# Cross attention: scores per group of 32 rows, bank pairs in a ring of three, and 1024 columns per operation

**Trace summary.** How to read it: one execution, slowest core, us unless ns; L and a number is a source line. 1 busy time by engine, 2 the same in 40 slices (tenths; PEclk the granted TensorE clock), 3 DMA queues, 4 the chain that set the end, 5 groups by cost and what they waited for, 6 DMA issues and landing times. The chain is left out here.

```text
span 1180.7 us, 16557 instructions
## 1 busy us (share of the span) xinstructions
PE 1056.1 (89%) x5276; PEld 826.6 (70%) x5276; DVE 716.5 (61%) x1651; ACT 536.5 (45%) x1396; POOL 502.8 (43%) x582
## 2 busy tenths in 40 slices
PE   8779999999699996899999987779999998978995
PEld 3458888888555553677777765568877877866784
DVE  2687685845487874577787566646276276273434
ACT  3235555566366664222222333545555555544324
POOL 1445343423200101346877764668187186283000
PEclk9999999999799998999999998979999999999998
DMA  7000000000300000566341201000000002000001
GB/s 246 1 0 2 2 1 1 1 1 2 101 1 1 1 1 18 132 200 189 94 112 54 72 1 72 1 0 1 1 1 2 1 1 107 4 1 1 1 1 36
DMA packets 37454, 43.22 MB, mean 37 GB/s; under 512 B 20373, under 2 KB 31574, under 8 KB 36728
## 3 DMA queue, kind: packets, MB, share of 16 engines
q1 hardware_dynamic: 37368, 42.16, 12.0%
HBM read 40.98 MB, written 1.18 MB: 36 GB/s over the span
## 5 line engine op out<-in xcount | busy, mean ns | idle before, releaser
L700 POOL TENSOR_SCALAR L_prob<-L_prob,L_rinv 128x128 f32<-128x128 f32 (+1 forms) x256 | 110.0, 443 | 189.9 <-DVE L_rinv L601 189.0
L460 ACT ACTIVATE L_prob<-bank,L_nmx 128x128 f32<-128x128 f32 (+1 forms) x256 | 105.0, 419 | 27.8 <-DVE L_nmx L597 27.6
L276 PE MATMUL bank<-w_hi,L_xh 128*128 128x512 f32 x192 | 90.9, 474 | 18.0 <-DVE L_xl L524 12.4
L1076 ACT ACTIVATE M_silu<-bank 128x512 f32<-128x512 f32 x52 | 31.1, 598 | 161.7 <-PE bank L1047 161.7
L1095 POOL TENSOR_TENSOR M_silu_w<-M_silu,M_spread 128x512 f32<-128x512 f32 x48 | 65.5, 1365 | 67.8 <-issue 29.4
L695 POOL TENSOR_TENSOR L_q_rot<-L_t_cos,L_t_sin 128x512 f32<-128x512 f32 x40 | 51.2, 1280 | 97.7 <-DVEq L573 97.7
L499 ACT ACTIVATE L_probT<-bank 128x384 f32<-128x384 f32 x128 | 62.5, 488 | 65.7 <-PE bank L338 63.4
L928 DVE TENSOR_REDUCE X_mx<-bank 128x2 f32<-128x512 f32 x128 | 80.2, 682 | 19.6 <-PE bank L858 19.6
L338 PE MATMUL bank<-ident,L_prob 128*128 128x128 f32 x384 | 65.4, 280 | 25.9 <-POOL L_prob L700 25.9
L909 ACT ACTIVATE X_probT<-bank 128x512 f32<-128x512 f32 x128 | 68.2, 606 | 37.3 <-PE bank L867 37.1
L276 PE MATMUL bank<-w_lo,L_xh 128*128 128x512 f32 x192 | 78.8, 410 | 0.0
(11 more groups left out here) (305 smaller groups left out, 2903.9 us busy)
## 6 DMA issues: line engine op xcount, KB each, us to landing
M_spread<-comb_rows SPq DMA_DIRECT2D x16, 384.0 KB, 3.6
wA<-in_L_attn_w_qkv SPq DMA_DIRECT2D x4, 1280.0 KB, 11.6
M_spread<-comb_rows SPq DMA_DIRECT2D x16, 256.0 KB, 5.2
raw_g<-in_L_ffn_wg SPq DMA_DIRECT2D x16, 192.0 KB, 3.2
raw_u<-in_L_ffn_wu SPq DMA_DIRECT2D x16, 192.0 KB, 3.9
raw_d<-in_L_ffn_wd SPq DMA_DIRECT2D x8, 384.0 KB, 5.0
ffn_raw<-in_L_ffn_W SPq DMA_DIRECT2D x3, 1024.0 KB, 7.5
wA<-in_L_attn_Wq SPq DMA_DIRECT2D x4, 512.0 KB, 7.8
```

The costliest lines, as they stand in the source:

```text
L276: m = pe.matmul(b_proj[u % 2][:, :], x[:, kc, i * P:(i + 1) * P], ww, start=(kc == 0 and z == 0), stop=(kc == KC - 1 and z == 2))
L460: m = act.activation(prob[:, n % 3, c0:c1], b_score[n % 2][:, c0:c1], ACT.Exp, bias=nmx[:, n % 4, i:i + 1], scale=-1.0, accum_out=rsum[:, ...
L700: m = pool.tensor_scalar(prob[:, n % 3, c0:c1], prob[:, n % 3, c0:c1], rinv[:, n % 4, i:i + 1], 1.0, ALU.mult, ALU.mult)
```

**Timings so far.**

- median of 3 runs: 1180.95 us (1179.84 to 1184.26)
- profiled execution, its own time: 1182.51 us
- its span: 1180.7 us
- busy over the span: TensorE 1056.1, VectorE 716.5, ScalarE 536.5, GpSimd 502.8 us
- the stage's maxima reductions: first start 319.0, last start 443.8 us
- mean granted TensorE clock: 0.969

**Computes.**

```python
B, T, C = 4, 256, 256            # x: [4, 256, 256]; ctx_512 has 64 columns = 8 key/value heads of 8
def _L0_xattn_ref(q, k, v):
    NUM_Q_HEADS, NUM_KV_HEADS = 32, 8
    D, G = E // H, H // KV       # D = 8, G = 4 query heads for each key head
    scores = jnp.einsum('bkgsd,bktd->bkgst', qh, kh) / math.sqrt(D)
    weights = jax.nn.softmax(scores, axis=-1)
    out = jnp.einsum('bkgst,bktd->bkgsd', weights, vh)

x = _layernorm(x + _L0_attn_ref(x, ...))
x = _layernorm(x + _L0_xattn_ref(x, ctx_512, ctx_512))     # the stage of the change
x = _layernorm(x + _L0_ffn_ref(x, ...))                    # mixture of experts, and then layer 1
```

**Modification.** Keys are copied without the mask, and each head is contracted over its own 32 rows: the maxima of two heads and two query tiles are four matmuls of 256 columns, the scores of two heads two matmuls of 512. The six banks become three pairs; a fill takes a whole pair, and VectorE and ScalarE read 1024 columns in one operation (the keys use 256 of a pair). The copy of the accumulators moves from VectorE to ScalarE, the high-part cast from VectorE to GpSimd, and GpSimd clears only 8 of 32 columns of the stack. PSUM becomes one tensor, of which the banks are views.

```diff
-    RING, FILLS = 6, {"queries_shifted": 2, "keys": 1, "queries": 2, "scores": 2, "maxima": 2, "outputs": 2}
+    RING, FILLS = 3, ("queries_shifted", "keys", "queries", "scores", "maxima", "outputs")
...
-        kT = sb("kT", [P, 3, J, T], F32R)
+        kT = sb("kT", [P, 3, T], F32R)
...
+        pair = [cm.psum[:, 2 * s:2 * s + 2, :] for s in range(RING)]
+        acc = cm.psum[:, 6:8, :]
+        heads = lambda j: slice(SW * j, SW * (j + 1))
...
+        def scores_of(k):
+            return k // 4, k // 2 % 2, k % 2
...
-                        for h in range(2):
-                            to = wait_free(pe, kind, u, k, h)
-                            pe.matmul(to[:, :], qT[:, u % 2, g * T + i * P:g * T + (i + 1) * P],
-                                      kT[:, u % 3, 2 * h:2 * h + 2, :].rearrange("p j t -> p (j t)"),
-                                      start=True, stop=True).then_inc(filled[turn[kind, u, k, h][0]], 1)
+                        g, jp = k // 2, k % 2
+                        for i in range(TPB):
+                            for z in range(2):
+                                h = heads(2 * jp + z)
+                                m = pe.matmul(to[:, z, i * T:(i + 1) * T], qT[h, u % 2, g * T + i * P:g * T + (i + 1) * P],
+                                              kT[h, u % 3, :], start=True, stop=True, skip_group_check=True)
                     elif kind == "scores":
-                        for h in range(2):
-                            to = wait_free(pe, kind, u, k, h)
-                            pe.matmul(to[:, :], kT[:, u % 3, j, c * P:(c + 1) * P],
-                                      qTs[:, u % 2, h * 512:(h + 1) * 512], start=True, stop=True)                              .then_inc(filled[turn[kind, u, k, h][0]], 1)
+                        c, q, jp = scores_of(k)
+                        for z in range(2):
+                            h = heads(2 * jp + z)
+                            m = pe.matmul(to[:, z, :], kT[h, u % 3, c * P:(c + 1) * P],
+                                          qTs[h, u % 2, q * 512:(q + 1) * 512], start=True, stop=True)
...
-                        for j in range(J):
-                            m = act.activation(kT[:, u % 3, j, :], src[:, 0:T], ACT.Copy,
-                                               scale=cm.headmask[:, j:j + 1])
+                        act.activation(kT[:, u % 3, :], src[:, 0, 0:T], ACT.Copy).then_inc(read[turn[kind, u, k][0]], 1)
...
-                            act.activation(probT[:, k, h * 512:(h + 1) * 512], src[:, :], ACT.Exp, scale=scale)                               .then_inc(read[turn[kind, u, k, h][0]], 1)
+                        act.activation(probT[:, J * c + 2 * jp:J * c + 2 * jp + 2, q * 512:(q + 1) * 512], src, ACT.Exp,
+                                       scale=scale).then_inc(read[turn[kind, u, k][0]], 1)
+                    elif kind == "values" and k == 1:
+                        act.wait_ge(summed, 2 * u + 2)
+                        act.activation(outT[:, u % 2, :].rearrange("p (s n) -> p s n", s=2), acc, ACT.Copy)\
+                           .then_inc(outT_ready, 1)
...
-                            dve.tensor_reduce(mx[:, u % 2, i, g, 2 * h:2 * h + 2],
-                                              src[:, :].rearrange("p (j t) -> p j t", j=2), AX, ALU.max)                               .then_inc(read[turn[kind, u, k, h][0]], 1)
+                        dve.tensor_reduce(mx[:, u % 2, :, g, 2 * jp:2 * jp + 2].rearrange("p i j -> p j i"),
+                                          src.rearrange("p j (i t) -> p j i t", i=TPB), AX, ALU.max)\
+                           .then_inc(read[turn[kind, u, k][0]], 1)
...
-                            if half == 0 and b + 1 < B:
-                                high(b + 1)
-                    elif kind == "values" and k == 1:
-                        dve.wait_ge(summed, 2 * u + 2)
-                        for h in range(2):
-                            m = dve.tensor_copy(outT[:, u % 2, h * 512:(h + 1) * 512], acc[h][:, :])
-                        m.then_inc(outT_ready, 1)
...
-                        pool.memset(qstack[:, b], 0.0).then_inc(stack_zero, 1)
+                        pown.up(pool.memset(qstack[:, b, :, :, :, 3 * D:SW], 0.0))
...
+                    v = pown.up(pool.tensor_copy(x_hi[:, :, :], X[:, TPB * b:TPB * (b + 1), :]))
```

More of the change, by code:

```diff
@@ L719, in cross_attention_stage @@
 def cross_attention_stage(nc, cm, kstack, vstack, prefetch, pad):
-    X, bank, ident = cm.X, cm.bank, cm.ident
+    X, ident = cm.X, cm.ident
     G, D, J, SW = 4, 8, 4, 32
@@ L756, in cross_attention_stage @@
                 order.append(("values", u - 1, 0))
-    RING, FILLS = 6, {"queries_shifted": 2, "keys": 1, "queries": 2, "scores": 2, "maxima": 2, "outputs": 2}
-    turn, n_fill = {}, 0
+    RING, FILLS = 3, ("queries_shifted", "keys", "queries", "scores", "maxima", "outputs")
+    turn = {}
     for item in order:
-        for h in range(FILLS.get(item[0], 0)):
-            turn[item + (h,)] = (n_fill % RING, n_fill // RING)
-            n_fill += 1
+        if item[0] in FILLS:
+            turn[item] = (len(turn) % RING, len(turn) // RING)
     with ExitStack() as ctx:
@@ L779, in cross_attention_stage @@
         mx = sb("mx", [P, 2, TPB, G, J])
-        rden = sb("rden", [P, 2, G, J])
+        rden = sb("rden", [P, 2, G * J])
         att = sb("att", [P, 2, TPB, C])
         ln = LayerNorm(sb, sem)
[L784 to L787, removed]
+        filled = [sem(f"pair_filled{s}") for s in range(RING)]
+        read = [sem(f"pair_read{s}") for s in range(RING)]
         stack_ready = sem("stack_ready")
@@ L792, in cross_attention_stage @@
         vown = Count(sem("vector_own"))
-        acc = (bank[6], bank[7])
-        tile_of = lambda k: (k // G, k % G)
-        chunk_of = lambda k: (k // J, k % J)
+        pown = Count(sem("pool_own"))
+        pair = [cm.psum[:, 2 * s:2 * s + 2, :] for s in range(RING)]
[3 more added lines that the diff above has]
+            return k // 4, k // 2 % 2, k % 2
         def wait_filled(eng, *fill):
@@ L801, in wait_filled @@
             eng.wait_ge(filled[s], r + 1)
-            return bank[s]
+            return pair[s]
         def wait_free(eng, *fill):
@@ L814, in wait_read @@
             for k in ks:
-                for h in range(FILLS[kind]):
-                    s, r = turn[kind, u, k, h]
-                    last[s] = r + 1
+                s, r = turn[kind, u, k]
+                last[s] = r + 1
             for s, r in last.items():
@@ L830, in _ @@
                     b, half = u // 2, u % 2
[L831 to L837, removed]
+                    if kind in FILLS:
@@ L838, in _ @@
                         if kind == "queries":
                             pe.wait_ge(stack_ready, b + 1)
-                        else:
+                        elif kind == "queries_shifted":
                             pe.wait_ge(maxima_in, u + 1)
-                        for h in range(2):
-                            to = wait_free(pe, kind, u, k, h)
[L844 to L853, removed]
+                        elif kind == "maxima" and k == 0:
@@ L854, in _ @@
                             wait_read(pe, "keys", u, [0])
                             wait_read(pe, "queries", u, [0])
-                        for h in range(2):
-                            to = wait_free(pe, kind, u, k, h)
-                            pe.matmul(to[:, :], qT[:, u % 2, g * T + i * P:g * T + (i + 1) * P],
-                                      kT[:, u % 3, 2 * h:2 * h + 2, :].rearrange("p j t -> p (j t)"),
-                                      start=True, stop=True).then_inc(filled[turn[kind, u, k, h][0]], 1)
-                    elif kind == "scores":
-                        c, j = chunk_of(k)
-                        if k == 0:
-                            wait_read(pe, "queries_shifted", u, [0])
-                        for h in range(2):
-                            to = wait_free(pe, kind, u, k, h)
-                            pe.matmul(to[:, :], kT[:, u % 3, j, c * P:(c + 1) * P],
-                                      qTs[:, u % 2, h * 512:(h + 1) * 512], start=True, stop=True)                              .then_inc(filled[turn[kind, u, k, h][0]], 1)
+                        elif kind == "scores" and k == 0:
+                            wait_read(pe, "queries_shifted", u, [0])
+                        elif kind == "outputs":
+                            pe.wait_ge(outT_ready, u + 1)
@@ new lines, in _ @@
+                        to = wait_free(pe, kind, u, k)
+                    if kind == "keys":
+                        for i in range(TPB):
+                            m = pe.transpose(to[:, 0, i * P:(i + 1) * P],
+                                             kstack[:, TPB * b + i, half * P:(half + 1) * P], ident[:, :])
+                    elif kind in ("queries", "queries_shifted"):
+                        for g in range(G):
```

(89 more changed lines are left out.)

**Predicted.** No single engine was taken to fill the 16.9 us cross-attention unit; 11.6 us of work plus 2.9 of handovers gives 14.5, saving 2.4 in about seven units, 17 us, plus some 2 us elsewhere: 1162 us, range 1150 to 1176.

**Effect.** Run time went up by 1.3%.

The changed kernel took 1196.84 us (median of 4 runs, 1196.5 to 1202.18) against 1182.61 us for the kernel before in the same comparison: a ratio of 1.0132, 95% interval 1.0102 to 1.0163. It is slower by 1.3%, where 1162 us, 1.7% faster, had been forecast.

What follows compares the result with a forecast made beforehand.

Steps and rivals of the forecast that it cites:

- the period then becomes 11.6 plus the same 2.9, 14.5 us: Cross-attention unit: ScalarE's 11.6 us of work plus unchanged 2.9 us of ring handovers gives 14.5 us, 2.4 saved a unit.
- the forecast's 16.9: Cross-attention before the change: one unit, half a batch's heads, starts every 16.9 us, from value blocks at 373.08 and 440.78.
- Row groups overlap: TensorE in cross-attention: if matmuls in different row groups overlap in pairs, scores and maxima fall from 7.5 to about 4 us.
- The savings on VectorE and ScalarE: Cross-attention work per unit: VectorE falls from about 14 us to 11.5, ScalarE from 12.4 to about 11.6.
- The rival that was named: Cross-attention: row groups don't overlap, three-pair ring lengthens handovers; half a microsecond more a unit gives 1185 us; slower: chance 0.06.

**Why the prediction was wrong.**

**The main cause.** The change hands PSUM over two banks at a time. With the row groups taken back out, so that TensorE's clock stayed at 1.00, the rest of the change still took 1191.2 us, 1.0% over the kernel before. A kernel of six single banks that waited for both banks of a step before its first matmul took 1191.0 us, and the same kernel waiting for and finishing each bank by itself took 1179.1 us: 11.9 us for the handover, 10.0 of them in this stage, with ratios to the kernel before of 1.0070 (1.0048 to 1.0091) and 0.9973 (0.9951 to 0.9995). The two differ in nothing else; how much is due to the wait and how much to the order in which the banks are finished was not separated.

**The second cause** is the clock. With the 32-row matmuls the mean granted clock from 340 to 440 us was 0.85, against 1.00, and what their overlap saves at full clock went into stretches at half clock. With the bank-by-bank handover the row groups took 7.9 us more than 128 rows (1187.0 against 1179.1), with six banks waited for by twos 9.6 more (1200.6 against 1191.0; ratios 1.0182 and 1.0070).

In the whole change the two causes hardly add up. In the traces, one for each kernel, the cross-attention stage takes 156.1 us before, and 154.7 with 128 rows and bank-by-bank handover. It takes 165.9 with three pairs and 128 rows, 166.2 with 32 rows and bank-by-bank handover, and 167.4 with both. Either is enough for nearly the whole loss, so taking out only one of them wins back 1.2 to 1.5 us in these traces. (With six banks waited for by twos they do nearly add: 164.7 with 128 rows and 174.9 with 32.) That the handover is put first rests on the medians: six single banks handed over one by one in place of the pairs brought the whole change from 1196.8 to 1187.0 us (ratios 1.0132 and 1.0046, intervals apart), 128 rows only to 1191.2 (1.0101, intervals overlapping).

**The step that failed** was "the period then becomes 11.6 plus the same 2.9, 14.5 us". The forecast summed up each engine's work in a unit, took the busiest engine, and added the handover time that the kernel before showed. Only the work was cut. In the changed kernel a unit at full clock takes 16.7 us, not 14.5: handover is not a constant but the part that the change made worse. With bank-by-bank handover and 32 rows it takes 15.2 us, so 1.5 of the missing 2.2 us are the paired handover; where the other 0.7 goes was not traced. One term that the forecast put at nothing is the change between 32-row matmuls and transposes of 128 rows, which takes 0.42 us where a step of 32-row matmuls takes 0.23. TensorE takes its work in order, so while it waits for the second bank it can't fill the first, which is free; and in the changed kernel VectorE and ScalarE get nothing until both banks are filled. VectorE lost about 14 us of work in the stage (10.3 of copies, 3.7 of reductions) and gained 28 us of idle time (19.6 to 47.4) ahead of its reductions.

**The premise that the clock would stay** was not stated. All sizes were taken at full clock. Where the clock is halved, the same half of a unit takes 13.5 us instead of 9.3. With such stretches in it the mean unit is 18.4 us, 1.3 more than the 17.1 of before (the forecast's 16.9 was a mean of four other units).

**Row groups overlap:** right. In the changed kernel at full clock the four maxima matmuls of a step take 0.23 us up to the next 32-row weight load (395.04 to 395.27 us in its trace), where the same four at 128 rows take 0.46 (395.67 to 396.13). The forecast unit of 14.5 us is nearly that of another kernel, one that hands over single banks at full clock (15.2).

**The savings on VectorE and ScalarE:** right in size and worth little. Their work in the changed kernel adds up to about 12.0 and 11.7 us a unit (busy times of the stage over eight units), against 11.5 and 11.6 forecast. A reduction of 1024 columns takes 1.22 us against 1.29 for two of 512, as in these rows of the kernel before and of the changed one:

```profile
368.97 1.29 DVE L928 TENSOR_REDUCE X_mx<-bank 128x2 f32<-128x512 f32 x2 [0.60 <-PE bank L858]
399.22 1.22 DVE L909 TENSOR_REDUCE X_mx<-psum 128x4 f32<-128x1024 f32 x1
```

Moving the accumulator copy to ScalarE and the cast to GpSimd is harmless: with these moves, 128 rows and single banks the kernel took 1179.1 us, a ratio of 0.9973 (0.9951 to 0.9995), with units of 17.2 us against 17.1 before. VectorE had about 1.7 us a unit less to do there and the unit was no shorter, so VectorE was not what the units waited for.

**The rival that was named** had the right side with half of the reason: it said that row groups would not overlap, and also that the ring of three pairs would lengthen each handover. The second half was the main cause, though not through the number of slots: with 128 rows, six banks waited for by twos cost the same as three pairs (1191.0 and 1191.2 us). Its price, half a microsecond a unit, was too low: in the kernels with 128 rows the paired handover cost 1.2 us a unit (18.4 against 17.2).

How far the clock costs time within the whole change is less certain: 1.0132 with 32 rows and 1.0101 with 128 overlap in their intervals. Which property of the 32-row matmuls the clock follows was not isolated; added 128-row matmuls did not raise it (0.79), but they also brought in about 0.2 us at each switch of rows and took 1236.6 us. The last 2.6 of the 14.0 us lie behind this stage, where both kernels do the same work; the ten kernels that were profiled take 709.7 to 717.1 us there, so 2.6 us is within their spread.

**What to carry to other kernels.**

Where several engines pass buffers round and none is saturated, the sum of each engine's work does not give the time: look at what an in-order engine holds back while it waits. Merging two buffers into one operation saved 0.07 us of VectorE time for each pair here, and handing them over together cost 12 us of the kernel's time; wait for each buffer just before it is filled, and finish it before the next. Where two causes cost the same time, undoing one of them can show little: undo both, and each alone. Before matmuls are shrunk to row groups, ask whether TensorE's clock will stay, and read the granted clock of the stage first when the result is in.

**What the runs showed of the hardware.**

- The granted clock fell with 32-row matmuls at a busy share at which it stayed up with 128 rows. With 32 rows, bank by bank, it dropped to 0.50 near 379 us after 16 us in which TensorE was busy for 14.4 (90%); with 128 rows and pairs it stayed at 1.00 from 340 to 440 us at 87.8%, and with the copy back on VectorE at 85.5%, with gaps of 1.47 us. The Trainium skill, page "TensorE: Matmul & The Clock Gate", Part 1, says that the clock depends on how busy the array has been. Here the share of time in which matmuls ran does not predict it: from 340 to 440 us it fell in all the kernels with 32-row matmuls and in none of those without. Nor did unbroken work bring it back at once: with 32 rows, bank by bank, it stayed at 0.50 from 418 to 436 us with matmuls running for 17.96 of the 18 us. Which property of these matmuls it follows is not shown.
- After the idle stretch ahead of the stage the clock returned at about 323 us in the kernel before and between 344 and 346 us in the changed one, during a block of value matmuls of 128 rows (342.80 us, 3.29 long).
- A switch between 128-row and 32-row matmuls cost about 0.2 us each way (0.31 us against 0.12, and 0.44 against 0.23).
